# A decoder layer on one core: a new beginning, shorter norms, and the mask's products right behind the scores

**Trace summary.** One profiled execution on the slowest core, in us unless ns is written; L12 is line 12 of the kernel. 1 busy time (PEld: TensorE's weight loads), 2 busy tenths in 40 slices (PEclk: granted clock), 3 DMA queues, 4 the chain that ended last, 5 costly groups with the idle time before them and its releaser, 6 DMA issues.

```text
span 889.0 us, 19046 instructions
## 1 busy us (share of the span) xinstructions
PE 781.8 (88%) x7648; PEld 625.1 (70%) x7648; DVE 567.3 (64%) x933; ACT 404.9 (46%) x617; POOL 382.8 (43%) x620
## 2 busy tenths in 40 slices
PE   5679768889999999999999999999989989779875
PEld 5545556677777787777787878877768777556764
DVE  1243336667777776767677777777776687575452
ACT  2213332555454545455545555454545454355320
POOL 3313442144536362636354553536343646213454
PEclk9675888999999999999999999999999999799997
DMA  8961546774757657474657474756657363350000
GB/s 184 151 124 49 97 60 91 104 97 59 113 80 109 84 91 101 69 105 69 108 76 111 66 110 62 119 75 109 84 83 93 55 98 59 63 59 3 13 13 25
DMA packets 72872, 73.81 MB, mean 83 GB/s; under 512 B 8208, under 2 KB 66384, under 8 KB 72784
## 3 DMA queue, kind: packets, MB, share of 16 engines
q1 hardware_dynamic: 71888, 71.52, 53.0%
q10 hardware_dynamic: 896, 1.07, 0.7%
HBM read 17.43 MB, written 4.19 MB: 24 GB/s over the span
## 4 chain that ended last, share of the span: by engine, by line
PE 68%; DVE 18%; POOL 3%; issue 3%; DMA 3%; ACT 3%; SPq 2%; POOLq 0%; DVEq 0%; ACTq 0%
PE general L403 18%; DVE row_max L690 10%; PE general L555 9%; PE summed L508 9%; PE general L565 6%; PE logit L490 5%; PE score L463 5%; PE score L476 4%; PE score L465 3%; PE general L524 3%; PE score L467 2%; DMA stack_ks<-p_lo 2%; PE general L531 2%; DVE p_lo L673 1%; SPq L363 1%
## 5 line engine op out<-in xcount | busy, mean ns | idle before, releaser
L690 DVE TENSOR_REDUCE row_max<-score 128x4 f32<-128x1024 f32 (+1 forms) x251 | 273.9, 1091 | 146.8 <-PE score L476 100.7
L628 ACT ACTIVATE probs<-logit 128x768 f32<-128x768 f32 (+1 forms) x250 | 229.1, 917 | 180.8 <-PE logit L490 179.1
L787 POOL TENSOR_SCALAR_AFFINE_SELECT probs<-probs 128x512 f32<-128x512 f32 x128 | 82.1, 642 | 165.6 <-ACT probs L628 165.6
L555 PE MATMUL general<-t_hi_x,gate_up 128*128 128x256 f32 x384 | 97.1, 292 | 2.4 <-DVE t_lo_x L664 2.1
L555 PE MATMUL general<-t_lo_x,gate_up 128*128 128x256 f32 x384 | 92.8, 281 | 0.0
L621 ACT COPY o_un<-summed 128x256 f32<-128x256 f32 x128 | 47.8, 373 | 74.7 <-PE summed L508 73.3
L555 PEld LDWEIGHTS general<-t_hi_x,gate_up 128*128 128x128 f32 x384 | 73.4, 191 | 4.2 <-DVE t_lo_x L664 2.3
L403 PE MATMUL general<-t_hi_x,w_hi 128*128 128x256 f32 x192 | 61.9, 322 | 15.2 <-POOL t_lo_x L772 13.3
L555 PEld LDWEIGHTS general<-t_lo_x,gate_up 128*128 128x128 f32 x384 | 73.6, 192 | 0.0
L802 POOL TENSOR_SCALAR minus<-moments_s 128x2 f32<-128x2 f32 x16 | 3.7, 233 | 148.9 <-DVE moments_s L744 148.9
L508 PE MATMUL summed<-probs,values_s 128*32 128x256 f32 (+1 forms) x1088 | 64.7, 359 | 2.7 <-POOL probs L787 1.6
(11 more groups left out here) (130 smaller groups left out, 1911.8 us busy)
## 6 DMA issues: line engine op xcount, KB each, us to landing
stack_qs<-p_hi SPq DMA_DIRECT2D x66, 128.0 KB, 4.2
stack_ks<-p_hi SPq DMA_DIRECT2D x66, 128.0 KB, 4.2
stack_qc<-p_hi SPq DMA_DIRECT2D x60, 128.0 KB, 4.3
stack_kc<-p_hi SPq DMA_DIRECT2D x60, 128.0 KB, 4.1
stack_qs<-p_lo SPq DMA_DIRECT2D x34, 128.0 KB, 4.9
stack_ks<-p_lo SPq DMA_DIRECT2D x34, 128.0 KB, 5.3
landed_ctx<-ctxt_dram SPq DMA_DIRECT2D x16, 256.0 KB, 4.5
rows<-x_dram SPq DMA_DIRECT2D x16, 256.0 KB, 5.3
```

The lines of the kernel that those rows point to most:

```text
L555: last = nc.tensor.matmul(two(bank)[:, c, :], gate_up[:, int(kind == "up"), k, h * P:(h + 1) * P], part[:, k, :], start=(k == 0 and part i ...
L628: nc.scalar.activation(probs[:, PAIR_AT[step], :, 0:width], sides[SIDE[step]][:, :, 0:width], ACT.Exp, scale=CROSS_SCALE if what == "c" el ...
L690: nc.vector.tensor_reduce(dst, src, AX, ALU.max, negate=True).then_inc(sem["row_max"], 1)
L787: nc.gpsimd.affine_select(out=blocks, in_=blocks, compare_op=ALU.is_ge, fill=0.0, base=0, pattern=[[0, 2], [0, 2], [1, P]], channel_multip ...
```

**Old kernel.**

| | before |
|---|---|
| median of 3 runs | 891.15 us |
| profiled execution: its time / its span | 890.77 / 889.0 us |
| granted TensorE clock, mean | 0.938 |
| PE busy | 781.8 us (88%), 7648 matmuls |
| DVE busy | 567.3 us (64%) |
| ACT busy | 404.9 us (46%) |
| POOL busy | 382.8 us (43%) |

**Reference program.**

```python
x = layernorm(x + self_attention(x, w_qkv, w_o))              # causal, scores / 16
x = layernorm(x + cross_attention(x, ctx, Wq, Wk, Wv, Wo))    # with biases, scores / 4
x = layernorm(x + (silu(x @ wg.T) * (x @ wu.T)) @ wd.T)       # hidden 768, int weights / 127
```

**Patch.**

`EARLY_MASKS = SEQS` puts the mask's products of every self stage between the scores and the logits of the slot. The transfers of the ones into all four key stacks are issued first on the sync queue. A new step `filler` issues dummy matmuls at five places: 10 of them just before slot 0, and 4 each in slots 10 to 13. The context's first split and projections, and steps of the first and last sequences, move to other slots. A norm subtracts the mean and multiplies by `rstd` in one operation, without `minus` and `shift`.

```diff
-EARLY_MASKS = 3
+EARLY_MASKS = SEQS
...
-ONES_AT = {"s1": 3.4, "c1": 3.5, "c0": 3.6}
+ONES_AT = {"s0": -9.6, "s1": -9.59, "c1": -9.58, "c0": -9.57}
+
+FILLERS = {-0.35: 10, 10.05: 4, 11.05: 4, 12.05: 4, 13.05: 4}
...
-    ("split", "x"): ("s", -12.55), ("project", "sq"): ("s", -10.2), ...
+    ("split", "x"): ("s", -12.35), ("project", "sq"): ("s", -10.4), ...
...
-    ("split", "x"): {0: -7.6, 1: -8.55, 2: -14.45, 12: -13.6, 14: -13.55, 15: -6.6},
+    ("split", "x"): {0: -7.6, 1: -8.55, 2: -14.45, 3: -11.35, 12: -13.6, 14: -13.55, 15: -7.6},
-    ("project", "sq"): {0: -2.3, 1: -8.45, 2: -13.5, 13: -11.2, 15: -4.5}, ("project", "sk"): {0: -1.3, 1: -8.4, 2: -11.3, 15: -3.3},
+    ("project", "sq"): {0: -4.3, 1: -8.25, 2: -8.6, 13: -11.2, 15: -4.5}, ("project", "sk"): {0: -1.3, 1: -8.4, 2: -6.5, 15: -3.3},
...
-    ("split", "ctx"): {1: -12.5, 12: -10.55, 14: -10.3, 15: -12.6}, ...
-    ("value", "cv"): {1: -4.6},
+    ("split", "ctx"): {0: -20, 1: -12.5, 12: -10.35, 14: -10.2, 15: -12.6},
+    ("value", "cv"): {0: -13, 1: -5.6, 3: -5.6},
+    ("project", "ck"): {0: -15}, ...
...
+    for t, count in FILLERS.items():
+        put(t, "filler", "", 0, count)
...
                 if kind == "ones":
+                    sp.wait_ge(ones_set, 1)
                     ones(sp, what)
...
+                if kind == "filler":
+
+                    for _ in range(i):
+                        nc.tensor.matmul(flat(summed), w_hi[:, 0, 0, 0:P], w_hi2[:, 0:2 * SEQ], start=True, stop=True)
...
-                    if step == ("project", "sk", 0, 0):
-                        act.wait_ge(ones_set, 1)
-                        ones(nc.scalar, "s0")
...
-                    nc.gpsimd.tensor_scalar(minus[:], mo[:, :, 0], -1.0, None, ALU.mult)
                     settle(nc.gpsimd.tensor_scalar(ve[:], mo[:, :, 1], EPS, None, ALU.add))
                     settle(nc.gpsimd.tensor_tensor(rstd[:], ve[:], half[:], ALU.pow))
-                    settle(nc.gpsimd.tensor_tensor(shift[:], minus[:], rstd[:], ALU.mult))
                     for m in range(TT):
-                        last = nc.gpsimd.tensor_scalar(mine[:, m, :], mine[:, m, :], rstd[:, m:m + 1], shift[:, m:m + 1], ALU.mult, ALU.add)
+                        last = nc.gpsimd.tensor_scalar(mine[:, m, :], mine[:, m, :], mo[:, m, 0:1], rstd[:, m:m + 1], ALU.subtract, ALU.mult)
```

More of the change, by code:

```diff
@@ L57 @@
 ELSEWHERE = {
[4 rows of a table removed]
[4 rows of a table added]
     ("gate", "", 0): {0: 27.5, 2: 29.6, 13: 28.7, 14: 27.7, 15: 24.7}, ("up", "", 0): {12: 30.8, 13: 28.75, 14: 27.75, 15: 24.72},
[2 rows of a table removed]
[L65 to L68, removed]
-    ("value", "cv"): {1: -4.6},
+    ("gate", "", 1): {0: 28.75, 1: 30.65, 3: 31.4, 12: 30.85, 13: 29.7, 14: 28.7, 15: 25.75},
+    ("up", "", 1): {0: 31.55, 13: 29.75, 14: 28.75, 15: 25.75}, ("gate", "", 2): {3: 33.4, 12: 32.6, 13: 30.7, 14: 29.6, 15: 25.8},
+    ("up", "", 2): {1: 33.8, 3: 33.9, 13: 31.75, 14: 29.75, 15: 25.85}, ("down", ""): {13: 32.9, 14: 30.9, 15: 26.9},
+    ("norm", "y"): {13: 34.95, 14: 30.95, 15: 28.95}, ("split", "ctx"): {0: -20, 1: -12.5, 12: -10.35, 14: -10.2, 15: -12.6},
[4 rows of a table added]
 }
-LATER = {"act": {}, "dve": {"transpose": 0.62, "project": 0.62, "gate": 0.62, "up": 0.62, "value": 0.62, "maxima": 0.1}, "pool": {"transpose": 0.3, "up": 0.3, "split": 0.3}, "sp": {}}
+LATER = {"act": {}, "dve": {"transpose": 0.62, "project": 0.62, "gate": 0.62, "up": 0.62, "value": 0.52, "maxima": 0.1}, "pool": {"up": 0.2, "split": 0.3, "transpose": 0.2}, "sp": {}}
 def schedule():
@@ L279, in decoder_layer @@
         moments = {w: sb("moments_" + w, [P, TT, 2]) for w in ("s", "c", "y")}
-        minus, ve, rstd, shift = (sb(name, [P, TT]) for name in ("minus", "ve", "rstd", "shift"))
+        ve, rstd = (sb(name, [P, TT]) for name in ("ve", "rstd"))
         general = stack.enter_context(nc.psum_tensor("general", [P, BANKS, 512], f32))
```

**Forecast.** TensorE was taken to set the pace from 200 us, waits and a lowered clock before; 891 - 16 (beginning) - 1 (norms) + 16 (masks) = 890 us, put at 888 for extra early idle time, range 871 to 904.

**Outcome.** The kernel now needs 2.8% more time.

The kernel with the change takes 915.48 us (median of 4 runs, 913.47 to 917.32); the kernel before, beside it, 890.34 us. The ratio is 1.0281 (95% interval 1.0261 to 1.0300): 25 us slower. The profiled execution took 915.88 us, its span 914.1 us, at a mean granted clock of 0.945 (0.938 before).

A forecast was written before the change was run, and what follows sets the result against it.

The forecast's parts named there:

- the masks: Self stages, mask products between scores and logits: 0.33 us for each of 104 pairs, 34 us, less 18 of waits; net 16 more.
- the beginning: Start of the kernel, up to 175 us: higher clock, earlier transfers and context work, less the fillers' cost; 16 us less.
- the norms: Norms on GpSimd lose two small operations of about 0.2 us each, counting only near the end: 1 us less.
- the credit for the waits: Scores' waits for the reduce in self stages, 21 us over 104 pairs, shrink as it starts 0.25 us earlier: 18 gone.
- the dummy matmuls hold the clock: Between 60 and 90 us, 26 dummy products fill waits: about 14 us less if the clock holds; 16 fillers cost 4 back.

**Why the prediction was wrong.**

The measured outcome, 25 us slower, has one main cause: **putting the mask's products between the scores and the logits**. Done alone in the kernel before, it took the time from 890.9 to 916.3 us; undone alone in the changed kernel, it brought 915.5 down to 893.1 us. The changed kernel is then slower by about as much as the masks alone because the rest nearly cancels: the new beginning gains 9 us (881.9 alone), and the new norms take 4 to 11 us of it back.

Against a forecast of 16 us less for the beginning, 1 less for the norms and 16 more for the masks, the medians of kernels that differ by one part gave 9.0 less, 11.2 more and 22.4 more: 890.9 - 9.0 + 11.2 + 22.4 = 915.5 us. The three add up by construction, as each run differs from the next by one part. All three missed to the slow side, by 7, 12 and 6 us.

**The mechanism of the masks was forecast; their net price was not.** The prediction read from the trace before that the block of scores, logits and masks gets longer, as TensorE changes twice more between 48-row tiles and full-height products, and put it at 0.33 us for each of 104 pairs. With the same product behind the block it measured 1.40 against 1.02 us, 0.38 us; where transposes of the maxima or the weighing follow, the next work starts 0.28 or 0.19 us later (medians of the timelines), so 0.33 was a fair mean. A kernel with the masks moved ahead of the scores has those extra changes no more, while its logits start nearly as late as in the change (0.65 and 0.75 us into the block). From the last full-height product ahead of the block to the second one behind it, it took 1.32 us, against 1.61 in the change and 1.23 in the old order, and the kernel 16.4 us less by the medians (899.0 us), 23.6 by the profiled spans. What follows the mask's products makes part of the price: tiles start 0.33 us after the first of them, a full-height product 0.14 us. In the changed kernel's trace the weight load starts with its matmul at each change of height, and 0.12 us ahead between two full-height products; that these late loads are what costs is argued, not shown. The Trainium skill, "TensorE: Matmul & The Clock Gate", Part 3, section "The mechanism", says that a load is pulled ahead of running matmuls when it targets rows that do not conflict with theirs, or the background weight buffer. The loads between full-height products agree with it; at the changes of height, where the tiles' rows are among the full array's, no load came ahead. In the order with the masks ahead, 0.09 us a block above the old order isn't explained.

**In the masks' term the step that failed is the credit for the waits: "I take 18 us of them as gone".** The scores' waits on the row maxima, 17.4 us between 200 and 700 us, fell by only 9.6 us, to 7.8, when the masks alone were moved; over 104 pairs that is about 11.6 us (9.6 x 21 / 17.4), not 18. The prediction's own numbers pointed there: a reduce that starts 0.25 us earlier, in the 30 waits of that stretch, is 7.5 us, or 9 over all pairs. So 8 pairs a sequence at 0.33 us make 2.6 us, less 0.9 us of waits that go with each sequence, and leave the 1.7 us that a sequence was seen to lose in that kernel. Over 13 stages this is 22 us, where the prediction put 16; 25.4 were measured. A wait that goes in some pairs doesn't pay for a price charged in all of them, and TensorE was busy 475 of the 500 us, so nearly all of the price landed on the end.

**The largest miss by the medians is the norms: forecast at 1 us less, "only near the end", they cost 4 to 11 us, and not only there.** The prediction counted the two small operations that go, and put nothing for the large one that is rewritten. The operation on 128x256 values went from 559 to 1228 ns, 96 times, 64 us more work on GpSimd. GpSimd also masks the exponentials that TensorE weighs next: TensorE stood idle for them 1.6 us in every kernel with a quick row operation and 4.8 to 5.3 us in every kernel with the slow one. In the steady part the new norms alone cost 0.5 us a sequence, where the same kernel with the old norms lost nothing. For one norm near the end, from the first operation to the last row, it is 3.56 us instead of 2.81 by the timelines (884.74 to 888.30, 883.32 to 886.13). The price is 11.2 us by the medians (893.1 and 881.9) and 6.8 by the profiled spans, of which 2.7 stood before the first row operation. With the mean added as a negated copy the operation took 556 ns, and the kernel 877.5 us in one run.

**The beginning was forecast at 16 us less and gave 13, of which 9 remained.** The clock did come up: 0.88 and 1.00 at 60 and 70 us in the changed kernel, against 0.50 from 60 to 90 us before. But that the dummy matmuls hold the clock and are worth 14 us less 4 is not borne out: without them the beginning alone took 882.6 against 881.9 us by the medians. Its profiled execution had a clock of 0.50 from 50 to 70 us and reached the first norm 6 us later than with them, so some part of the gain may be theirs. The earlier transfers and context work, moved together here, are what is left as the source of the rest; they weren't tried one by one. After 615 us, 6 of the 13 us went again, 4 of them about 657 to 708 us, where the granted clock was 0.72 and 0.76 in two slices of 10 us and 1.00 before. The prediction left out the new places of the last sequences, which may be the cause; it isn't shown, as the kernel with only the masks moved, with the old places, lost 4.2 us there from one self norm to the next (16.8 us behind at 638 us, 21.0 at 687), where 1.7 is its usual loss.

**What to carry to other kernels.**

Where TensorE is busy 95% of the time, price a new order of its matmuls by the distance from the last product ahead of the block to the same product behind it, in rows of either order, and charge that to every pass; credit a wait only for the passes that have one, and only by as much as its releaser starts earlier. Keep tiled products of the same height together. An operation that is rewritten to save two small ones must be priced anew itself, and with it the waits of whoever stands behind it on its engine: subtracting the mean read from the moments took twice the time of the old form here.

**What the runs showed of the hardware.**

- On GpSimd, `(x - mean) * rstd` over 128x256 float32 values took 1228 ns with the mean read from the moments, and `(x + minus) * rstd` 556 ns; `x * rstd + shift` took 559 ns.
- The same ten matmuls of a pair, from the full-height product ahead of them to the second one behind, took 1.23 us (tiles, tiles, masks), 1.32 us (masks, tiles, tiles) and 1.61 us (tiles, masks, tiles) at a granted clock of 1.00. Two mask products were followed by a full-height product 0.14 us after the first started, by tiles after 0.33 us.
- Without the 26 dummy matmuls one execution shows a granted clock of 0.50 between 50 and 70 us, with TensorE busy 8.2 and 8.4 us of each 10; with them the same slices show 1.00 and 0.70. The medians of the two kernels were 882.6 and 881.9 us.
